# A mixture-of-experts and attention kernel whose on-chip buffers in the shared region begin 64 bytes lower

## The chip, the cores and the metric

The kernel runs on one core of one Trainium2 chip. The time is the device time of one execution in microseconds (us); lower is better. The figure that counts is the median over the timed executions.

## What is computed

The input x has 4 batches of 256 rows of 512 float32 values, so 1024 tokens in all. Three blocks are added onto it in turn: a mixture of experts, attention with one head of width 128, and the same mixture of experts again.

```python
def _L0_ffn_ref(x, W_gate, b_gate, W_e, b_e):          # E = 8 experts, 512 x 512 each
    logits = x @ W_gate + b_gate
    _, top_idx = jax.lax.top_k(logits, 2)
    y_all = jax.nn.relu(jnp.einsum('bsd,edh->bseh', x, W_e) + b_e)
    y = jnp.take_along_axis(y_all, top_idx[..., None], axis=2)
    return y.mean(axis=2)

x = x + 0.5 * ffn(layernorm(x))
x = x + attention(layernorm(x))      # d = 128, softmax over the 256 rows of the batch
x = x + 0.5 * ffn(layernorm(x))
```

## The kernel before

All work is laid out by hand: each engine has its own list of instructions, and semaphores join them. There is no scheduler and no planner; the order on each engine is the order of the code.

**An expert stage** (there are two, `f` = 0 and 1). The rows of x are normalised into `xn`, stored to DRAM by ACT's queue (L522), transposed on TensorE (L687), copied to `xt_gate` and multiplied by the gate weights (L700). VectorE picks two experts for each token and ranks them (`choose`, `split_rank`, `route`); TensorE turns marks and ranks into a list of tokens sorted by expert (L736, from `mark` and `row_hot`), which VectorE makes into the indices `place` and `tok` (L1085 to L1087, with `place_lo` as a temporary between two of these instructions). Then 23 tiles of 128 (token, expert) pairs follow, in `experts` of each engine:

- GpSimd gathers the tile's rows into `xg` by an indirect DMA (L439);
- TensorE transposes them, four blocks of 128x128 (L748), one tile ahead;
- ScalarE copies the result to `xt_hi` as float32r (L567), and VectorE writes the rest to `xt_lo` (L1100);
- TensorE multiplies: 12 matmuls of 512 columns into one PSUM buffer (L763), in three groups of four: xt_hi by whi, xt_hi by wlo, xt_lo by whi. The stationary operand is a 128-column slice (512 bytes in each partition) of `xt_hi` or `xt_lo`; the moving one is a 512-column slice (2048 bytes) of the float32r weights `whi` or `wlo`, its place being taken from the expert's number in a register;
- VectorE adds the bias (L1108), ScalarE applies the relu into `yrow` (L574), GpSimd scatters the rows to DRAM (L447).

```python
for rows, w in ((xt_hi, whi), (xt_hi, wlo), (xt_lo, whi)):
    if rows is xt_lo:
        pe.wait_ge(xt_made, made)
    for c in range(NC):
        last = pe.matmul(y_ps[t % 2][:], rows[:, t % 2, c * P:(c + 1) * P],
                         w[:, bass.ds(e * WE + c * H, H)],
                         start=(n == 0), stop=(n == 3 * NC - 1))
```

On TensorE a tile is the transposes of tile t+1, then the product of tile t. The first stage's 23 tiles run from about 60 to 134 us, the second's from 215 to 289 us.

**Attention** lies between them: for each batch q and k (L811, stationary `wqkv`, moving `xt_att`), v (L820, stationary `xt_att`, moving `wqkv`), scores (L829, both operands `qk`), transposed probabilities (L837), the mix (L845, stationary `v`, moving `pt`) and the output projection (L855, stationary `prob`, moving `wo`). These operands are plain float32, and each such matmul of the code appears as two instructions in the trace.

**Where the buffers lie.** `sb(...)` takes the next free bytes of every partition, in the order of the calls, each size rounded up to 32 bytes; an `ExitStack` that closes gives its bytes back, so that what follows lies over it. First come the large buffers, then the small ones, and behind these the shared region, in which three sets of buffers lie over each other. Byte addresses within a partition of the buffers that matter:

| buffer | read by TensorE as | before | past a multiple of 128 | after | past a multiple of 128 |
|---|---|---|---|---|---|
| `whi`, `wlo` | moving | 32896, 98432 | 0 | the same | 0 |
| `be_bc`, `wqkv`, `wo` | moving or stationary | 163968, 180352, 186496 | 0 | the same | 0 |
| `ident`, `before`, `ones` | moving or stationary | 193504, 194016, 194272 | 96 | the same | 96 |
| `xn`, `xg` | stationary | 196544 | 64 | 196480 | 0 |
| `xt_hi` | stationary | 202688 | 64 | 202624 | 0 |
| `xt_gate` | moving | 204736 | 64 | 204672 | 0 |
| `xt_lo` | stationary | 206784 | 64 | 206720 | 0 |
| `xt_att`, `xn_more` | both; stationary | 208832 | 64 | 208768 | 0 |
| `qk`, `v`, `prob`, `pt`, `ones_row` | both | 212928 and on | 64 | 64 lower | 0 |
| `mark` | moving (bf16) | 219008 | 0 | 218944 | 64 |
| `row_hot` | stationary (bf16) | 221472 | 32 | 221408 | 96 |
| `ypre`, `yrow`, `z_rows`, `z_last` | not read by TensorE | 210880 and on | 64 | 64 lower | 0 |
| `z_mid` | not read by TensorE | 180352 | 0 | the same | 0 |

Of the kernel before, what the change touches and what calls it, by code (L numbers as in the profile page):

```python
# [5 lines left out]
P = 128  # L6
# [12 lines left out]
def macaron_kernel(nc, x_in, w_qkv, b_qkv, w_o, b_o, w_gate, b_gate, w_e, b_e, out):  # L19
# [22 lines left out]
    NS = T * TOP_K // P + E - 1  # L42
# [11 lines left out]
    with ExitStack() as ctx:  # L54
        def sb(name, shape, dt=F32, at=ctx):
            return at.enter_context(nc.sbuf_tensor(name, shape, dt))
# [56 lines left out]
        rank_u = sb("rank_u", [P, J], U32)  # L113
        slot_r = sb("slot_r", [P, J], U32)
        rank_t = sb("rank_t", [P, J], U32)
        place_lo = sb("place_lo", [P, NS])
        place = sb("place", [P, NS], U32)
        tok = sb("tok", [P, NS], U32)
        eid_f = sb("eid_f", [1, NS])
# [10 lines left out]

        with ExitStack() as shared:
            xn = sb("xn", [P, XN, H], at=shared)
            xt_gate = sb("xt_gate", [P, NC, S], at=shared)
            with ExitStack() as part:
                xn_more = sb("xn_more", [P, NT - XN, H], at=part)
                ones_row = sb("ones_row", [1, P], at=part)
                in_tile = sb("in_tile", [P, J, NS], at=part)
                mark = sb("mark", [P, 2, J, NS], BF16, at=part)  # L140
                above = sb("above", [P, E, NT], at=part)
                passed = sb("passed", [1, NS, E], at=part)

                row_hot = sb("row_hot", [P, J, P], BF16, at=part)
                picked = sb("picked", [P, NT, TOP_K, E], at=part)
                start_t = sb("start_t", [P, J], at=part)
                slot_t = sb("slot_t", [P, J], at=part)
            with ExitStack() as part:
                xt_att = sb("xt_att", [P, NC, S], at=part)  # L150
                qk = sb("qk", [P, 2, S], at=part)
                v_ring = [sb(f"v{i}", [P, TB, D], at=part) for i in range(2)]
                prob = sb("prob", [P, TB, S], at=part)
                pt = sb("pt", [P, TB, S], at=part)
                ot = prob[:, 0, :]
                z_rows = sb("z_rows", [P, ZB, TOP_K, H], at=part)
# [1105 lines left out]
```

## Time and profile before

| | |
|---|---|
| median of 3 executions | 308.17 us (308.06 to 309.02) |
| the profiled execution | 310.12 us, of which its span (first to last instruction) is 308.4 us |
| busy: TensorE matmul, VectorE, GpSimd, ScalarE | 250.2, 182.6, 148.7, 98.5 us |
| busy: TensorE weight loads | 183.7 us |
| mean granted clock of TensorE | 0.88 of full speed |

The profile lists, for one execution, every instruction with its start and its length. Matmuls overlap: the length of one holds its way through the array, so the pace of a run of matmuls is read from the starts, or from the length of the run less the length of one.
### The profile page before, as it was taken

To read this page: it belongs to the slowest core of one execution; us is meant where nothing else is said; L and a number is where in the kernel's file an instruction comes from. 1 tells how busy PE (TensorE), PEld (TensorE's weight loads), DVE (VectorE), ACT (ScalarE), POOL (GpSimd) and SP (SyncE) were. 2 spreads that over 40 slices of the span, in tenths; PEclk is the share of its full clock that TensorE was granted. 3 is DMA by queue.
4 is the path that set the end of the run, shared out by engine and by line. 5 is a ranking of instruction groups with operands and counts; after the bars stand their busy time and mean duration, and the time that the engine had idled before them with its cause. 6 is when DMAs were issued, how large, how long until landed. Compare 5 with 4: busy or idle time off the path is not lost. (4 is left out here: it accounts for less than half of the span.)

```text
span 308.4 us, 4811 instructions
## 1 busy us (share of the span) xinstructions
PE 250.2 (81%) x1271; PEld 183.7 (60%) x1272; DVE 182.6 (59%) x387; ACT 98.5 (32%) x177; POOL 148.7 (48%) x152
## 2 busy tenths in 40 slices
PE   6828717799999999976999996639999999999500
PEld 2404403488888888844878774314888888888300
DVE  3999999534444443477778657783344344443691
ACT  0654805123323324211324534211223323324100
POOL 4482682636566565324954500005366566563450
PEclk9575755999999999997999998956999999999955
DMA  7996820584444434624130111103354434345892
GB/s 251 382 403 206 315 83 0 145 272 161 145 162 143 131 130 160 198 68 141 67 136 2 68 70 57 56 26 102 104 167 156 150 129 152 123 159 201 268 344 94
DMA packets 22434, 47.24 MB, mean 153 GB/s; under 512 B 4237, under 2 KB 4877, under 8 KB 22417
## 3 DMA queue, kind: packets, MB, share of 16 engines
q0 software_dynamic: 7360, 20.46, 20.6%
q1 hardware_dynamic: 12208, 22.35, 20.5%
q10 hardware_dynamic: 2850, 4.23, 3.7%
q8 instruction: 8, 0.13, 0.2%
q14 instruction: 8, 0.07, 0.1%
HBM read 32.34 MB, written 18.35 MB: 164 GB/s over the span
## 5 line engine op out<-in xcount | busy, mean ns | idle before, releaser
L447 POOL DMA_INDIRECT z_dram<-yrow,place x46 | 46.8, 1017 | 59.8 <-ACT yrow L574 50.3
L1100 DVE TENSOR_TENSOR xt_lo<-tp_ps,xt_hi 128x512 fp32r<-128x512 f32 x46 | 31.8, 692 | 57.6 <-ACT xt_hi L567 56.4
L439 POOL DMA_INDIRECT xg<-xn_dram,tok x46 | 46.4, 1009 | 33.7 <-DVE tok L1087 18.7
L574 ACT ACTIVATE yrow<-ypre 128x512 f32<-128x512 f32 x46 | 29.1, 632 | 100.7 <-DVE ypre L1108 62.1
L567 ACT ACTIVATE xt_hi<-tp_ps 128x512 fp32r<-128x512 f32 x46 | 26.8, 582 | 11.8 <-PE tp_ps L748 11.8
L748 PE MATMUL tp_ps<-ident,xg 128*128 128x128 f32 x184 | 28.2, 277 | 2.0 <-DMA xg<-xn_dram,tok 1.6
L432 POOL TENSOR_TENSOR rstd<-var_eps,neg_half 128x2 f32<-128x2 f32 x12 | 9.4, 786 | 42.1 <-DVE var_eps L953 39.9
L1108 DVE TENSOR_TENSOR ypre<-y_ps,be_bc 128x512 f32<-128x512 f32 x24 | 16.6, 692 | 21.8 <-PE y_ps L763 21.8
L748 PEld LDWEIGHTS tp_ps<-ident,xg 128*128 128x128 f32 x184 | 22.9, 141 | 10.1 <-DMA xg<-xn_dram,tok 2.6
L763 PE MATMUL y_ps<-whi,xt_hi 128*128 x96 | 28.1, 415 | 0.7 <-issue 0.7
L763 PE MATMUL y_ps<-whi,xt_lo 128*128 x96 | 26.3, 396 | 0.0
L763 PE MATMUL y_ps<-wlo,xt_hi 128*128 x96 | 26.3, 395 | 0.0
L763 PE MATMUL qk_ps<-whi,xt_hi 128*128 x88 | 25.9, 416 | 0.0
L308 POOL TENSOR_TENSOR wlo<-raw,whi 128x1024 fp32r<-128x1024 f32 x8 | 21.1, 2649 | 9.7 <-ACT whi L517 9.7
L763 PE MATMUL qk_ps<-whi,xt_lo 128*128 x88 | 24.1, 396 | 0.0
L763 PE MATMUL qk_ps<-wlo,xt_hi 128*128 x88 | 24.1, 396 | 0.0
L1108 DVE TENSOR_TENSOR ypre<-qk_ps,be_bc 128x512 f32<-128x512 f32 x22 | 15.2, 691 | 13.9 <-PE qk_ps L763 11.9
L763 PEld LDWEIGHTS y_ps<-whi,xt_lo 128*128 128x128 f32 x96 | 18.0, 188 | 4.4
L763 PEld LDWEIGHTS y_ps<-wlo,xt_hi 128*128 128x128 f32 x96 | 18.0, 188 | 4.3
L687 PE MATMUL tp_ps<-ident,xn 128*128 128x128 f32 x80 | 13.6, 327 | 8.2 <-issue 4.8
L667 PE MATMUL rk_ps<-ones 128*128 128x512 bf16 x52 | 17.3, 494 | 2.4 <-POOL neg_half L403 2.4
L763 PEld LDWEIGHTS qk_ps<-whi,xt_lo 128*128 128x128 f32 x88 | 16.5, 188 | 4.0
(138 smaller groups left out, 395.7 us busy)
## 6 DMA issues: line engine op xcount, KB each, us to landing
raw<-in_L_ffn_W_e_dram SPq DMA_DIRECT2D x16, 512.0 KB, 6.3
z_rows<-z_dram SPq DMA_DIRECT2D x8, 512.0 KB, 3.8
xn_dram<-xn ACTq DMA_DIRECT2D x12, 256.0 KB, 2.2
x<-in_L_attn_x_dram SPq DMA_DIRECT2D x4, 512.0 KB, 5.7
z_last<-z_dram SPq DMA_DIRECT2D x4, 512.0 KB, 5.9
out_dram<-x SPq DMA_DIRECT2D x8, 256.0 KB, 3.7
xn_dram<-xn_more ACTq DMA_DIRECT2D x4, 256.0 KB, 2.7
z_rows<-z_dram SPq DMA_DIRECT2D x4, 256.0 KB, 2.8
```

What stands on the lines that cost most here:

```text
L308: eng.tensor_tensor(half(wlo, n), half(raw, n), half(whi, n).bitcast(F32), ALU.subtract).then_inc(done, 1)
L432: pool.tensor_tensor(rstd[:, s:s + TB], var_eps[:, s:s + TB], neg_half[:], ALU.pow).then_inc(rstd_made, 1)
L439: pool.indirect_dma_start(out=xg[:, t % XG, :], out_offset=None, in_=xn_dram[f][:, :], in_offset=bass.IndirectOffsetOnAxis(ap=tok[:, t:t + ...
L447: pool.indirect_dma_start(out=z_dram[f][:, :], out_offset=bass.IndirectOffsetOnAxis(ap=place[:, t:t + 1], axis=0), in_=yrow[:, t % YB, :], ...
L567: act.activation(xt_hi[:, t % 2, :], tp_ps[(n0 + t) % 2][:], ACT.Copy).then_inc(tp_copied, 1)
L574: act.activation(yrow[:, t % YB, :], ypre[:, t % 2, :], ACT.Relu, scale=HALF_MEAN).then_inc(yrow_made, 1)
L667: pe.matmul(bank[:], ones[:], ones[:].unsqueeze(1).broadcast_to([P, 4, P]), start=True, stop=True)
L687: last = pe.transpose(tp_ps[n % 2][:, c * P:(c + 1) * P], xn_at(m)[:, c * P:(c + 1) * P], ident[:])
L748: last = pe.transpose(tp_ps[(n0 + t) % 2][:, c * P:(c + 1) * P], xg[:, t % XG, c * P:(c + 1) * P], ident[:])
L763: last = pe.matmul(y_ps[t % 2][:], rows[:, t % 2, c * P:(c + 1) * P], w[:, bass.ds(e * WE + c * H, H)], start=(n == 0), stop=(n == 3 * NC ...
L1100: dve.tensor_tensor(xt_lo[:, t % 2, :], tp_ps[(n0 + t) % 2][:], xt_hi[:, t % 2, :].bitcast(F32), ALU.subtract).then_inc(xt_made, 1)
L1108: dve.tensor_tensor(ypre[:, t % 2, :], y_ps[t % 2][:], be_bc[:, bass.ds(e * H, H)], ALU.add).then_inc(ypre_made, 1)
```

## The change

`place_lo` (23 float32, 96 bytes with rounding) moves out of the row of small buffers into the shared region, behind `picked`. A buffer `gap` of 32 bytes, used by nothing, is put in front of the shared region. So the small buffers from `place` to `pinv` begin 96 bytes lower, and everything in the shared region 64 bytes lower, but for `start_t` and `slot_t`, which lie behind `place_lo` and begin 32 bytes higher. No instruction is added, removed or put elsewhere on any engine; only addresses change.

```diff
         rank_t = sb("rank_t", [P, J], U32)
-        place_lo = sb("place_lo", [P, NS])
         place = sb("place", [P, NS], U32)
...
+
+        gap = sb("gap", [P, 8])
         with ExitStack() as shared:
             xn = sb("xn", [P, XN, H], at=shared)
             xt_gate = sb("xt_gate", [P, NC, S], at=shared)
...
                 picked = sb("picked", [P, NT, TOP_K, E], at=part)
+                place_lo = sb("place_lo", [P, NS], at=part)
                 start_t = sb("start_t", [P, J], at=part)
```

## Rows read from the trace of the kernel before

**Rows 1.** Busy time by stretch; us, busy (instructions) of each engine, clock, DMA share, GB/s.
```profile
core 0: us, PE busy (x) PEld busy (x) DVE busy (x) ACT busy (x) POOL busy (x), PEclk, DMA share, GB/s
60.00:120.00 60.00, 60.00 (x296) 49.13 (x297) 24.89 (x36) 20.24 (x37) 34.51 (x35) 1.00 0.50 163
...
142.00:204.00 62.00, 54.55 (x324) 40.85 (x321) 45.81 (x129) 21.63 (x52) 22.02 (x20) 0.91 0.19 69
...
213.80:290.00 76.20, 74.67 (x365) 60.57 (x364) 31.85 (x47) 25.32 (x46) 41.65 (x42) 1.00 0.49 160
```

**Rows 2.** The chain that ended last, second expert stage: start us, us, what.
```profile
218.29 0.44 PE tp_ps L748 x4
218.72 2.80 PE qk_ps L763 x12
...
283.09 0.44 PE tp_ps L748 x4
283.52 2.80 PE qk_ps L763 x12
```

**Rows 3.** Timeline of TensorE, one tile of the second stage: start us, us.
```profile
241.16 1.18 PE L763 MATMUL y_ps<-whi,xt_hi 128*128 x4
242.18 1.10 PE L763 MATMUL y_ps<-wlo,xt_hi 128*128 x4
243.11 1.10 PE L763 MATMUL y_ps<-whi,xt_lo 128*128 x4
244.04 0.60 PE L748 MATMUL tp_ps<-ident,xg 128*128 128x128 f32 x4
244.40 0.48 PE L763 MATMUL qk_ps<-whi,xt_hi 128*128 x1
```

**Rows 4.** Timeline of TensorE, other matmuls; last two: length in ns of one.
```profile
133.61 2.76 PE L667 MATMUL rk_ps<-ones 128*128 128x512 bf16 x12
...
146.02 2.32 PE L811 MATMUL qk_ps<-xt_att,wqkv 128*128 128x256 f32 x10
...
150.84 1.03 PE L829 MATMUL sp_ps<-qk 128*128 128x256 f32 x4
...
157.58 1.03 PE L845 MATMUL sp_ps<-pt,v 128*128 128x256 f32 x4
...
L811 PE MATMUL qk_ps<-xt_att,wqkv x32: 379/379/792, 143.8 to 155.1; 128*128 128x256 f32 x32
...
L667 PE MATMUL v_ps<-ones 128*128 128x512 bf16 x3 | 0.8, 379 | 0.0
```

**Rows 5.** Weight loads of four lines: ns min/median/max, first and last start.
```profile
L811 PEld LDWEIGHTS qk_ps<-xt_att,wqkv x9: 190/190/190, 146.0 to 147.8; 128*128 128x128 f32 x9
...
L820 PEld LDWEIGHTS v_ps<-wqkv,xt_att x15: 190/192/192, 148.2 to 149.7; 128*128 128x128 f32 x15
...
L829 PEld LDWEIGHTS sp_ps<-qk x12: 190/190/192, 150.7 to 173.3; 128*128 128x128 f32 x12
...
L763 PEld LDWEIGHTS y_ps<-wlo,xt_hi x36: 188/188/188, 222.5 to 275.0; 128*128 128x128 f32 x36
```

**Rows 6.** Groups by line on VectorE: busy us, mean ns | idle before.
```profile
L1139 DVE TENSOR_TENSOR x<-x,z_last 128x512 f32<-128x512 f32 x2 | 1.4, 680 | 0.0
...
L1139 DVE TENSOR_TENSOR x<-x,z_mid 128x512 f32<-128x512 f32 x1 | 0.7, 677 | 0.0
```

**Rows 7.** The token list's matmuls, second stage; in brackets the idle time before.
```profile
207.67 0.88 PE L736 MATMUL g_ps<-mark,row_hot 128*128 128x46 bf16 x16 [3.23 <-ACT mark L556]
```

**Rows 8.** DMA issues by line (KB each, median us to landing), and one of TensorE's waits (us, times, longest).
```profile
z_rows<-z_dram SPq DMA_DIRECT2D x8, 512.0 KB, 3.8
...
z_last<-z_dram SPq DMA_DIRECT2D x4, 512.0 KB, 5.9
...
z_mid<-z_dram SPq DMA_DIRECT2D x2, 512.0 KB, 6.3
...
PE tp_ps L748 <- DMA xg<-xn_dram,tok: 1.6, 2, 1.2
```

## The prediction

> **What bounds the kernel now.** I read the busy time by stretch first. In both expert stages the matmul row is full, 60.00 of 60 us and 74.67 of 76.20 us, at granted clock 1.00, while VectorE, ScalarE and GpSimd are busy for at most 34.51 of 60 and 41.65 of 76.20 us [rows 1]. In the attention stretch TensorE has 54.55 of 62 us. Overlapping matmuls count as busy, so I went on to the chain that ended last: over the second stage it is nothing but TensorE, 2.80 us of product and 0.44 us of transposes, over and over [rows 2]. Between the product at 218.72 and the one at 283.52 lie 20 tiles, so 64.80 / 20 = 3.240 us a tile. The first stage's 23 tiles, from about 60 us to the warm-up matmuls at 133.61 [rows 4], go at the same 3.2 us. With 23 tiles in each stage there are 22 steps from tile to tile in each, 44 in all, and two last products of 2.80 us: 44 x 3.24 + 2 x 2.80 = 148.2 us, about half the kernel, go at the pace of these matmuls. A nanosecond on each is 46 x 12 = 552 ns of the whole.
>
> Then the timeline of one tile gives that pace [rows 3]. From 242.18 to 244.04 eight matmuls start, so 1.86 / 8 = 0.2325 us each. The first four take 241.16 to 242.18, 1.02 us, because the first weight change behind the transposes is slower: with three gaps at 0.2325 the first is 0.32 us. Transposes and the step back take the remaining 0.36 us.
>
> Is 0.2325 the full pace? The runs beside it say no [rows 4]. Twelve bf16 matmuls of 512 columns take 2.76 us; less the length of the last, 0.38, that is 2.38 / 11 = 0.216 us each. Ten instructions of the float32 q and k projection take 2.32 us, so (2.32 - 0.38) / 9 = 0.216. An expert matmul pays 0.0165 us over that. This excess is the only thing in the trace on which the start of a buffer could plausibly act at scale, and it is what I price. (A lesser change than 0.3%, 0.9 us, or 1.7 ns on each of the 552 matmuls, can't be told from none.)
>
> **The change, part by part.** No instruction is added, removed or moved, on any engine or queue; the same waits end in the same order. What is left is whether a transfer or a read runs at another pace from its new address.
>
> *Stationary operands of the experts* (`xt_hi`, `xt_lo`, from 64 past a multiple of 128 to 0). No row has a float32r product with an aligned stationary operand. The bound below is the full pace of 0.216: eleven gaps a tile lose 0.0165 us each, 0.18 us, and over 46 tiles 8.3 us. The bound above is the same excess once more, 8.3 us slower. The nearest rows are the float32 matmuls, whose weight loads differ in alignment alone as far as I can tell: from aligned `wqkv` 190 ns each, from `xt_att` at 64 past 192, from `qk` at 64 past 190 [rows 5]. In the experts' own load, from 64 past, the figure is 188. So a load from 64 past costs at most 2 ns more, and even that is not uniform. I take 0.
>
> *Moving operands* (`xt_att`, `qk`, `pt`, `xt_gate`; the experts' `whi` and `wlo` begin on a multiple already and stay). The q and k projection streams `xt_att` from 64 past and runs at 0.216, the very pace of the bf16 run, so nothing is to be gained. Gain 0; nothing in the row excludes a loss, but an aligned stream that is slower than an unaligned one has no row for it.
>
> *Transposes* (stationary `xg`, `xn`). Four, with the step back to the product, take 244.04 to 244.40, 0.36 us [rows 3], beside `ident`, which stays 96 past. I have no aligned pair; the 2 ns above would give 8 ns a tile, 0.4 us in all. I take 0.
>
> *The token list* goes the other way: `mark` leaves a multiple of 128 and `row_hot` stays off one. Its sixteen matmuls take 0.88 us in each stage [rows 7]; ten per cent of that, twice, is 0.2 us. I take 0.
>
> *Other engines.* VectorE adds 512 columns from `z_last` (64 past) in 680 ns and from `z_mid` (a multiple of 128) in 677 [rows 6]: 3 ns, on a few instructions of the tail. These engines are not the bound in the expert stages, and in attention and the tail the number of such instructions is some dozens: 0.1 us at most. 0.
>
> *Transfers.* Loads of 512 KB land after 3.8 us in `z_rows`, 5.9 us in `z_last` (both 64 past), 6.3 us in aligned `z_mid` [rows 8]. The aligned one is no faster; what differs is how busy the queues are. TensorE waits for a gather just twice, 1.6 us in all. 0. Here a page says otherwise: the Trainium skill, DMA: Bandwidth & Descriptors, How a descriptor splits into AXI transactions, has a transfer begin at the 256-byte boundary below its start and pay for the unused bytes. The moved buffers go from 192 to 128 past such a boundary, which by that page is 68 beats in place of 70 for a 2048-byte row, an estimate of 3%; with a handful of transfers of 4 to 6 us on the path the sum would be about 0.5 us lower by it, still inside what can't be told.
>
> The sum is 0. The profiled execution took 310.12 us with a span of 308.4, which is 1.95 us above the median of 308.17; I apply the change to the median and forecast 308.2.
>
> A page speaks against the change altogether: the Trainium skill, SBUF — State Buffer, Specifications, gives 16 bytes as the unit of a line, and 64 is a multiple of it. By that page both addresses are alike, as in rows 5; no row here shows what the 0.0165 us of the expert matmuls is, and that is the hole in this argument.
>
> **The rivals.**
>
> *A. The excess goes away.* The weight load reads beside the full-rate float32r stream, and the two hinder each other only because the load begins in mid-block. For it: the excess shows only where 4-byte columns stream at full rate beside a load from 64 past, and is the same in every tile, so it is of structure and not of traffic. Against: rows 5. Price 8.3 us: 299.9. TensorE stays the bound, as GpSimd has 41.65 us in 76.20.
>
> *B. A part of it goes.* A slice of 512 bytes from 64 past touches five blocks of 128 bytes, an aligned one four. If the excess is paid by the block, a fifth of it goes: 3.3 ns x 552 = 1.8 us, so 306.4. With the transposes' 0.4 us it is 306.0. A half gives 4.1 us, 304.
>
> *C. Slower: both streams now begin alike.* Today the stationary slices lie 64 bytes off the weights' phase; afterwards both begin on a multiple of 128, and may meet in the same part of the memory. For it: the runs in which both operands lie on the same offset take 1.03 us for four [rows 4], so (1.03 - 0.38) / 3 = 0.217, against 0.216 where they differ. For float32r I take the effect four times over, 4 ns: 552 x 4 = 2.2 us, 310.4. It decides from 1.7 ns a matmul. Against: one nanosecond is near the rounding, and these runs follow directly on shorter matmuls.
>
> *D. The change doesn't reach what is slow.* The excess may belong to the moving stream, which is aligned already, or to the side where the results are written. Then nothing happens and the time is 308.2, as forecast.
>
> **How the numbers follow.** No effect above 0.3%, D with it: 0.48. A: 0.15. B in its various sizes: 0.23. C: 0.14. So faster 0.38, same 0.48, slower 0.14. The likeliest case alone spans 307.3 to 309.1. The range from 303.5 to 310.6 takes in it, B and most of C, and leaves out A and the far end of C.
>
> **What would show it.** If I am right, the tile period in the chain stays 3.24 us, eight matmuls of a tile start in 1.86 us, and the expert weight loads stay at 188 ns. A shows as 0.216 a matmul and a period near 3.06; B as a period of 3.14 to 3.21; C as a period of 3.29. A change of time with the period unmoved would mean that a term which I set to 0 (attention, the tail, a transfer) is the one that counts, and each has its stretch in the busy times. I am wrong if the period moves by over 0.02 us either way.

## The result and the profile after

| | before | after |
|---|---|---|
| median of 22 executions each | 308.64 us (307.84 to 311.00) | 307.52 us (305.61 to 310.31) |
| after / before | | 0.9954 [0.9935, 0.9973] |
| profiled execution, its span | 310.12 us, 308.4 us | 305.61 us, 303.9 us |
| busy: TensorE matmul, weight loads | 250.2, 183.7 us | 249.2, 182.9 us |
| mean granted clock | 0.88 | 0.915 |

By the ratio the changed kernel is faster by 0.46%, 1.4 us, with an interval of 0.8 to 2.0 us; the two medians lie 1.1 us apart. The forecast was no change that can be told.

The chain that ended last, second expert stage of the changed kernel, beside [rows 2]; start us, us, what:

```profile
216.23 2.78 PE qk_ps L765 x12
219.01 0.44 PE tp_ps L750 x4
219.45 2.75 PE y_ps L765 x12
...
277.11 2.75 PE y_ps L765 x12
279.86 0.44 PE tp_ps L750 x4
280.30 2.77 PE qk_ps L765 x12
```

The form is the same, nothing but TensorE. The products read 2.75 and 2.78 us in turn where each read 2.80. From the product at 216.23 to the one at 280.30 lie 20 tiles: 64.07 / 20 = 3.204 us a tile, against 3.240. With one more digit, over all steps of both stages, it is 3.2404 before and 3.2036 after, so 0.037 us less a tile, and over 44 steps 44 x 0.037 = 1.6 us.

The timeline of TensorE, two tiles of the second stage of the changed kernel, beside [rows 3]; start us, us:

```profile
251.24 1.18 PE L765 MATMUL y_ps<-whi,xt_hi 128*128 x4
252.25 1.07 PE L765 MATMUL y_ps<-wlo,xt_hi 128*128 x4
253.16 1.07 PE L765 MATMUL y_ps<-whi,xt_lo 128*128 x4
254.08 0.60 PE L750 MATMUL tp_ps<-ident,xg 128*128 128x128 f32 x4
254.43 1.18 PE L765 MATMUL qk_ps<-whi,xt_hi 128*128 x4
255.45 1.08 PE L765 MATMUL qk_ps<-wlo,xt_hi 128*128 x4
256.37 1.09 PE L765 MATMUL qk_ps<-whi,xt_lo 128*128 x4
```

Eight matmuls now start in 254.08 - 252.25 = 1.83 us in the first of the two tiles; in [rows 3] it was 1.86. In the second tile four start in 256.37 - 255.45 = 0.92 us, against 0.93. The transposes and the step back take 254.43 - 254.08 = 0.35 us as before, and the first group keeps its 1.01 to 1.02 us. So it is the gaps between product matmuls that shrink. Single starts give them in ns, to within 1 (the median tile; the first gap is the one behind the transposes, the last leads from the twelfth product matmul to the next transposes):

```
before          320 231 229 236 231 236 231 236 230 236 231 238
after, one tile 316 235 229 232 231 227 226 227 227 226 227 233
after, the next 314 235 233 236 224 231 236 228 233 231 226 235
```

Before, matmuls start about 231 and 236 ns apart in turn, and nearly all tiles are alike (39 of the 42 steps between tiles are 3.240 us). Now one tile has gaps of 226 to 227 from its sixth on (period 3.189 us), and the next has gaps of 224 to 236 throughout (3.217 us). None reaches the 216 ns of the full pace. Counted from 0, the faster tile is the odd one in the first stage and the even one in the second, so it goes with neither a PSUM buffer nor a half of `xt_hi`. That a tile inherits its pattern from what ran ahead of it would fit this; no run tests it.

The weight loads of the changed kernel, ns min/median/max, first and last start, beside [rows 5]:

```profile
L765 PEld LDWEIGHTS y_ps<-wlo,xt_hi x40: 187/188/188, 220.0 to 278.3; 128*128 128x128 f32 x40
```

A load is as long as before. The pace changed and the load's length did not.

Busy time by stretch of the changed kernel, cut where its stages begin and end; us, busy (instructions) of each engine, clock, DMA share, GB/s:

```profile
0.00:58.50 58.50, 38.77 (x170) 17.02 (x171) 50.28 (x118) 25.17 (x34) 31.48 (x40) 0.82 0.65 230
58.50:131.50 73.00, 72.98 (x361) 60.10 (x362) 30.43 (x44) 24.35 (x44) 40.07 (x41) 1.00 0.50 163
131.50:212.70 81.20, 64.42 (x382) 45.84 (x379) 57.80 (x167) 23.58 (x56) 30.03 (x28) 0.89 0.22 75
212.70:285.80 73.10, 73.01 (x360) 59.98 (x360) 30.64 (x45) 24.54 (x44) 40.18 (x42) 1.00 0.48 158
285.80:303.90 18.10, 0.00 (x0) 0.00 (x0) 12.39 (x14) 0.63 (x1) 5.72 (x5) 0.61 0.66 232
```

Each stage is still full of TensorE at clock 1.00. From the first product matmul's start to the last one's, the parts of the two profiled executions are:

| us | lead-in | stage 1 | between | stage 2 | tail |
|---|---|---|---|---|---|
| before | 59.87 | 73.50 | 81.86 | 73.49 | 19.63 |
| after | 58.52 | 72.60 | 81.66 | 72.62 | 18.45 |
| changed kernel with the old addresses (first experiment) | 58.82 | 73.51 | 81.89 | 75.05 | 19.03 |

The profiled executions differ by 4.5 us, the medians by 1.1. Only 0.90 + 0.87 = 1.8 us of the 4.5 is in the stages. The lead-in and the tail gave the rest, and they vary from execution to execution at the same addresses: the third row has a short lead-in as well. Whoever explains all of the 4.5 us explains noise.

### The profile page after: what moved, and what is told of

Its sections match the earlier page's. It is cut to its first block and busy times, and to the rows that moved or that the text cites. A ratio compares the mean times of both kernels' runs of the same rounds, so it can differ in the third digit from the quotient of the medians.

```text
span 303.9 us, 4811 instructions
## 1 busy us (share of the span) xinstructions
PE 249.2 (82%) x1271; PEld 182.9 (60%) x1272; DVE 181.5 (60%) x387; ACT 98.3 (32%) x177; POOL 147.5 (49%) x152
## 5 line engine op out<-in xcount | busy, mean ns | idle before, releaser
L310 POOL TENSOR_TENSOR wlo<-raw,whi 128x1024 fp32r<-128x1024 f32 x8 | 19.8, 2495 | 10.5 <-ACT whi L519 10.5
L669 PE MATMUL rk_ps<-ones 128*128 128x512 bf16 x52 | 18.3, 517 | 2.4 <-POOL neg_half L405 2.4
L765 PEld LDWEIGHTS qk_ps<-wlo,xt_hi 128*128 128x128 f32 x88 | 16.5, 188 | 3.8
```

The source lines that it names most:

```text
L310: eng.tensor_tensor(half(wlo, n), half(raw, n), half(whi, n).bitcast(F32), ALU.subtract).then_inc(done, 1)
L669: pe.matmul(bank[:], ones[:], ones[:].unsqueeze(1).broadcast_to([P, 4, P]), start=True, stop=True)
```

## The experiments

In all of them the period is the mean distance between tiles in full-clock stretches of both stages. In two profiled executions of one kernel it came out alike to 0.002 us (3.204 twice, 3.189 and 3.191), while the total time varies by 3 to 4 us between executions. So a run without an interval is judged by its period, and its time is given for completeness. "Distance" is the start of `xt_hi` and `xt_lo` less the start of `whi` and `wlo`, modulo 256. It is 64 before and 0 after. `xg`, which the transposes read, moves with the two in most runs: its own distance from the weights is 64 before, 0 after, and is named where it differs from theirs. All diffs are against the changed kernel unless said otherwise. Where the shared region had to move further down, `excl` and `used` (128 bytes together) went into the part behind `place_lo`; that move, written out once below, is called "the move of excl and used".

### Back to the old addresses

```diff
-        gap = sb("gap", [P, 8])
+        gap = sb("gap", [P, 24])
```

> The changed kernel with gap of 96 bytes in place of 32: everything in the shared region begins 64 past a multiple of 128 again, place_lo stays where the change put it. The changed kernel ran tile periods of 3.189 and 3.217 us in turn (mean 3.203) where before had 3.240, and gaps of 226 to 227 ns where before had 231 and 236. Theory 1 (the addresses in the shared region do it): the period is 3.240 again, gaps 231/236 in turn, time equal to before within 0.3%. Rival (the place of place_lo or of the small buffers does it): the period stays 3.203, time 0.5% under before.

Measured: 309.34 us, ratio 1.0006 [0.998, 1.0032]. The chain, second stage:

```profile
222.06 0.44 PE tp_ps L750 x4
222.50 2.81 PE y_ps L765 x12
...
283.63 0.44 PE tp_ps L750 x4
```

19 tiles in 283.63 - 222.06 = 61.57 us: 3.241, with the gaps of 231 and 236 ns again. Everything else of the change (the place of `place_lo`, the small buffers 96 bytes lower) leaves the period as it was; the start of the shared region sets it.

### Two places off a multiple of 64

```diff
-        gap = sb("gap", [P, 8])
+        gap = sb("gap", [P, 16])
```

> Gap of 64 bytes: the shared region begins 32 past a multiple of 128. Theory 1a (the number of 128-byte blocks that a 512-byte slice touches: five from anywhere but 0): 3.240 as before. Theory 1b (the phase of the weight load's reads against the moving stream's, whatever the blocks): a third value, neither 3.203 nor 3.240, or one of the two by chance. Theory 1c (64-byte blocks): between a multiple of 64, so worse than both, over 3.240.

Measured: 308.04 us, 0.9968 [0.9938, 0.9998], period 3.228.

```diff
-        gap = sb("gap", [P, 8])
```

> No gap: the shared region begins 96 past a multiple of 128. Theory 1a: 3.240. Theory 1b: a fourth value. Theory 1c: the same as 32 past, over 3.240.

Measured: 308.17 us, 0.9967 [0.9937, 0.9997], period 3.222. Both lie between before and after. In the periods a third and a half of the gain remain, with the buffers on no multiple of 64, so something finer than "begins on a block or not" is at work.

### The weights moved along

```diff
         x = sb("x", ...)
+        pad = sb("pad", [P, 16])
```

> The changed kernel with 64 bytes behind x: whi, wlo, wqkv, wo and everything after begin 64 past a multiple of 128, the shared region too. So the distance between the stationary slices and the moving ones is that of the changed kernel, and no operand of TensorE is aligned. Theory 1a (alignment of the stationary operand for itself): 3.240. Theory 1b (the distance of the two counts): 3.203. If the moving operand's own alignment counts as well: over 3.240.

Measured: 307.33 us, 0.9959 [0.9927, 0.9992]. The chain, second stage:

```profile
216.54 0.44 PE tp_ps L751 x4
219.75 0.44 PE tp_ps L751 x4
...
280.61 0.44 PE tp_ps L751 x4
```

(280.61 - 216.54) / 20 = 3.204, gap for gap the changed kernel, although no operand of an expert matmul begins on a multiple of 128 any more: all lie 64 past one. What the two kernels share is the distance, 0.

### 128 bytes lower

```diff
-        excl = sb("excl", [P, E])
...
-        used = sb("used", [1, YB, -(-NS // YB)])
...
                 place_lo = sb("place_lo", [P, NS], at=part)
+                excl = sb("excl", [P, E], at=part)
+                used = sb("used", [1, YB, -(-NS // YB)], at=part)
```

> The changed kernel with excl and used moved behind place_lo as well: the shared region begins 128 bytes lower than in the changed kernel, so at the same place past a multiple of 128. The runs so far: distance of the stationary slices from the moving ones, modulo 128, of 0: mean period 3.204 us (with both at 0 and with both at 64), 32: 3.228, 64: 3.240, 96: 3.222. Theory 1b with a pattern that repeats every 128 bytes: 3.189 and 3.217 in turn, mean 3.204. If the pattern is longer than 128 bytes: another value. If it repeats every 128: time 0.4 to 0.5% under before.

Measured: 307.97 us, 0.9982 [0.9959, 1.0005]. The chain, second stage:

```profile
219.85 0.44 PE tp_ps L750 x4
220.28 2.78 PE y_ps L765 x12
...
281.14 0.44 PE tp_ps L750 x4
```

61.29 / 19 = 3.226, mean of both stages 3.227. Every stationary operand of the stage still begins on a multiple of 128, and in the period two thirds of the gain are gone. A multiple of 128 is not the condition.

### The slices alone, and xt_lo alone

The move of excl and used, and:

```diff
-        gap = sb("gap", [P, 8])
+        gap = sb("gap", [P, 24])
...
+                pad_z = sb("pad_z", [P, 16], at=part)
...
+            pad_g = sb("pad_g", [P, 16], at=shared)
             xt_hi = ...
```

> xt_hi and xt_lo at 0 past a multiple of 128 as in the changed kernel, while xg, xn, xt_gate, xt_att, qk, v, prob and pt are at 64 as before. Theory: only the float32r products are touched, so the mean period is 3.20 to 3.21 us (the transposes' first load, which runs beside the last product's stream, may keep its 2 to 5 ns) and the time is that of the changed kernel, 0.4 to 0.5% under before. Rival (attention or the transposes carry part of the gain): period over 3.215, or the time within 0.2% of before.

Measured: 306.31 us in four executions, 0.993 [0.9904, 0.9956]. The chain, second stage:

```profile
215.94 0.44 PE tp_ps L752 x4
219.16 0.44 PE tp_ps L752 x4
...
280.35 0.44 PE tp_ps L752 x4
```

64.41 / 20 = 3.221, mean 3.219, over the 3.215 that the expectation left to its rival. Every tile now has, to 1 ns a gap, the slower of the two patterns of the changed kernel. `xt_hi` and `xt_lo` lie just as there; of what TensorE reads in the stage only `xg`, the transposes' operand, lies elsewhere. So its place seems to help decide in which of two patterns the product behind it runs. It is not the place of before, though: `xg` is 64 past a multiple of 128 as there, but its distance from the weights is 192 here and was 64 there. So no run moves the slices alone and leaves `xg` at its old distance. The low time is not explained by the period, which gives 44 x 0.021 = 0.9 us; with four executions I draw nothing from it.

With `pad_h` between `xt_hi` and `xt_lo` in place of `pad_g`, `xt_lo` alone has distance 0, and `xt_hi` has 192 as `xg` does:

```diff
-            pad_g = sb("pad_g", [P, 16], at=shared)
             xt_hi = ...
+            pad_h = sb("pad_h", [P, 16], at=shared)
```

> Only xt_lo at 0 past a multiple of 128; xt_hi, xg and the rest at 64. Four of a product's twelve weight loads come from xt_lo. If each load has its price by itself: the four gaps during which xt_lo's slices load fall to 226 or 227 ns and the others stay at 231 and 236: period about 3.240 - 4 x 0.007 = 3.213. If the price hangs on the pattern of all loads: the gaps of the xt_hi part change too.

Measured: one execution, 307.98 us; period 3.200. Only 4 of the 12 matmuls have `xt_lo` as their operand, and yet the whole gain is there, with every tile alike. From the run before to this one `xt_hi` alone moves, from 0 to 192, and the period goes from 3.219 to 3.200: the place of the slices counts by itself. The expectation, though, took `xt_hi` to be where it was before; it is 64 past a multiple of 128 as there, but at distance 192 and not 64, so this run can't tell whether each load has its own price. Distance 0 is nothing special for `xt_hi`, which sent me to 192 for all.

### Slices 16 bytes on

The move of excl and used, a `pad_z` of 40 floats in front of `z_rows`, the two buffers padded by 32 and 8 floats, the slices beginning 4 floats in:

```diff
-            xt_hi = sb("xt_hi", [P, 2, H], F32R, at=shared)
-            xt_lo = sb("xt_lo", [P, 2, H], F32R, at=shared)
+            xt_hi_buf = sb("xt_hi_buf", [P, 2 * H + 32], F32R, at=shared)
+            xt_hi = xt_hi_buf[:, 4:4 + 2 * H].rearrange("p (t h) -> p t h", t=2)
+            xt_lo_buf = sb("xt_lo_buf", [P, 2 * H + 8], F32R, at=shared)
+            xt_lo = xt_lo_buf[:, 4:4 + 2 * H].rearrange("p (t h) -> p t h", t=2)
```

> xt_hi and xt_lo 16 bytes past a multiple of 128, the weights at 0. If 16 bytes is the unit and all starts on it are alike: 3.204 us. If the phase counts in steps of 16: between 3.204 (distance 0) and 3.228 (distance 32), about 3.215. If 32 bytes is the unit and a slice that begins in the middle of it reads one more: above 3.228.

Measured: one execution, 308.29 us; period 3.247, the longest of all. The distances came out mixed, 144 for `xt_hi` and 16 for `xt_lo`, so it tells only that the pace can be worse than before too.

### The weights 256 bytes higher

```diff
+        iota_r = sb("iota_r", [P, P], BF16)
         x = sb("x", ...)
...
-        iota_r = sb("iota_r", [P, P], BF16)
```

> The changed kernel with iota_r (256 bytes) put in front of x's successor, so that whi, wlo and all up to it begin 256 bytes higher, the shared region where the changed kernel has it. Distance of the stationary from the moving start, modulo 512: 256 in the changed kernel (3.204 us), 128 in e5 (3.227), 320 in before (3.240); here 0. If the pattern repeats every 256 bytes: 3.189 and 3.217 in turn, mean 3.204, gap for gap. If not: another value, and 512 or more is the period.

Measured: one execution, 306.23 us. The chain, second stage:

```profile
216.37 0.44 PE tp_ps L750 x4
219.59 0.44 PE tp_ps L750 x4
...
280.44 0.44 PE tp_ps L750 x4
```

64.07 / 20 = 3.204, with tiles of 3.189 and 3.217 in turn as in the changed kernel. Between distances 256 and 0 the pattern repeats; between 0 and 128 it does not, by the run further up.

### Distance 192, from two sides

The move of excl and used, and `gap` of 24: all stationary operands at 64 past a multiple of 128, as before the change, but 64 bytes under the new place.

```diff
-        gap = sb("gap", [P, 8])
+        gap = sb("gap", [P, 24])
```

> Shared region 64 bytes under the changed kernel's: every stationary operand is 64 past a multiple of 128, as in before, at a distance of 192 modulo 256 (or 512) from the moving ones. Theory of the title (a start on a multiple of 128 is what counts): 3.240 us as in before. Theory of the distance: e7 had xt_hi at this distance and ran at 3.200, so 3.19 to 3.21 us and a time 0.4 to 0.6% under before, with nothing aligned.

Measured: 307.72 us, 0.9959 [0.9927, 0.999]. The chain, second stage:

```profile
219.34 0.44 PE tp_ps L750 x4
219.78 2.77 PE y_ps L765 x12
...
280.27 0.44 PE tp_ps L750 x4
```

60.93 / 19 = 3.207 in this stage and 3.187 in the first; the mean of 3.199 takes in the first two tiles of each stage, which are longer. This ends the reading by alignment: neither `xt_hi`, `xt_lo` nor `xg` begins on a multiple of 128, and the gain is whole.

The same distance with the shared region as in the changed kernel and the weights 64 higher (again the move of excl and used, and `gap` of 24, since `pad` pushes the rest up):

```diff
         x = sb("x", ...)
+        pad = sb("pad", [P, 16])
...
-        gap = sb("gap", [P, 8])
+        gap = sb("gap", [P, 24])
```

> The weights 64 bytes higher, the shared region where the changed kernel has it: the stationary slices on a multiple of 128, the moving ones 64 past, distance 192 as in e10. If only the distance counts: the period of e10 gap for gap, whatever it is. If alignment of the stationary slices counts by itself: nearer to the changed kernel's 3.204.

Measured: one execution, 307.23 us. The chain, second stage:

```profile
219.75 0.44 PE tp_ps L751 x4
220.19 2.75 PE y_ps L766 x12
...
280.30 0.44 PE tp_ps L751 x4
```

60.55 / 19 = 3.187 here, 3.207 in the first stage, mean 3.200. These are the two patterns of the run before, with the stages exchanged. Both operands lie 64 bytes apart between the two layouts, only the distance is common, and the mean period is too. So the same distance can give 3.187 or 3.207, and which of them a stage gets isn't settled by the distances alone; a difference of 0.02 us between two layouts can be such a choice.

### Is it the adding up in PSUM?

```diff
-                                             start=(n == 0), stop=(n == 3 * NC - 1))
+                                             start=True, stop=True)
```

> The changed kernel in which every one of a product's twelve matmuls starts its own sum (the products are not added up, so the expert outputs are those of the last matmul alone; all instructions and addresses are the changed kernel's). If the excess over 0.216 us belongs to the addition into PSUM: the gaps fall to 216 ns and the period to about 3.07 us. If it belongs to the reads of the operands: 3.204 us as in the changed kernel.

Measured: one execution, 308.17 us. The chain, second stage:

```profile
218.23 2.78 PE qk_ps L765 x12
221.01 0.44 PE tp_ps L750 x4
221.45 2.75 PE y_ps L765 x12
```

2.78 and 2.75 us as in the changed kernel, period 3.204, the same gaps. Tiles of 3.189 and 3.217 us come in turn as before. Whether the result overwrites or is added makes no difference, so the excess is not in the adding up. That the results' write itself plays a part is not excluded.

### Distances 160 and 96

The move of excl and used, and:

```diff
-        gap = sb("gap", [P, 8])
+        gap = sb("gap", [P, 16])
```

> The shared region 96 bytes under the changed kernel's. Distance of the stationary slices from the moving ones modulo 256: 160, 32 bytes from that of e5 (128: 3.227 us) and 32 from that of e10 (192: 3.199). If the price changes gradually with the distance: about 3.21. If it goes by steps of 64 bytes: a start off a multiple of 64 is no better than 3.22, as 224 (3.222) and 32 (3.228) were beside 192 (3.199) and 0 (3.204).

Measured: one execution, 308.31 us; period 3.234.

```diff
-        gap = sb("gap", [P, 8])
+        gap = sb("gap", [P, 32])
```

> The shared region 96 bytes above the changed kernel's: distance 96, between 64 (3.240 us) and 128 (3.227). Gradual: 3.235. Steps of 64 bytes with a price for starting off them: 3.24 or more.

Measured: one execution, 307.73 us; period 3.236. Both stay near the old pace.

### Fewer columns for each load

Against the kernel before, so that the last 128 columns of every expert's output are not computed:

```diff
-                            last = pe.matmul(y_ps[t % 2][:], rows[:, t % 2, c * P:(c + 1) * P],
-                                             w[:, bass.ds(e * WE + c * H, H)],
+                            last = pe.matmul(y_ps[t % 2][:, 0:3 * P], rows[:, t % 2, c * P:(c + 1) * P],
+                                             w[:, bass.ds(e * WE + c * H, 3 * P)],
```

> The kernel before (distance 64) with 384 columns streamed in each expert matmul in place of 512; the last 128 columns of each expert output are left uncomputed. The load of the next stationary slice stays as it is. Full pace for 384 columns, by the 216 ns for 512 of which 213 are in proportion to the columns: 162.5 ns. If the excess of 17.5 ns is paid once for each load: gaps of 180 ns in the mean. If it is in proportion to the columns streamed: 175.6. If it were a cost of the transition between float32r matmuls that has nothing to do with reads it would also be 180, which this run can't tell from the first.

Measured: one execution, 314.82 us beside 309.15 of the kernel before. The timeline of TensorE, first stage (the idle time before an instruction in brackets):

```profile
91.96 0.96 PE L763 MATMUL y_ps<-whi,xt_hi 128*128 x4 [0.18 <-issue]
92.76 0.85 PE L763 MATMUL y_ps<-wlo,xt_hi 128*128 x4
93.46 0.86 PE L763 MATMUL y_ps<-whi,xt_lo 128*128 x4
94.16 0.60 PE L748 MATMUL tp_ps<-ident,xg 128*128 128x128 f32 x4
94.90 0.44 PE L763 MATMUL qk_ps<-whi,xt_hi 128*128 x1
```

Eight matmuls start in 94.16 - 92.76 = 1.40 us, 175 ns each. Three quarters of 216 is 162, an estimate of the full pace; the excess is then some 13 ns, against 12.4 if it goes with the columns and 16.5 to 18 if it were a fixed price of each load. It leans to the first, but the pattern over distance may be another one for 384 columns, so it settles nothing.

The side effect is worth more: a quarter less work made this execution 5.7 us slower. The tile shown takes 2.94 us, from 91.96 to 94.90, but the steps from tile to tile now vary from 2.54 to 5.10 us, because TensorE waits. The waits are for ScalarE's copy into `xt_hi` (us in total, times, longest), of which the kernel before has none:

```profile
PE y_ps L763 <- ACT xt_hi L567: 9.4, 7, 2.2
PE qk_ps L763 <- ACT xt_hi L567: 5.9, 4, 2.0
```

The clock is not what slows the first stage. From 60 to 128 us it is 1.00 in both kernels; first the kernel before, then this one, columns as in the busy times above:

```profile
60.00:128.00 68.00, 68.00 (x337) 55.67 (x337) 28.47 (x42) 22.48 (x41) 38.52 (x39) 1.00 0.50 160
```

```profile
60.00:128.00 68.00, 56.17 (x323) 50.41 (x322) 26.52 (x39) 21.34 (x38) 36.64 (x38) 1.00 0.49 154
```

In the same time 323 matmul instructions run where there were 337; the first 20 tiles take 127.11 - 59.23 = 67.9 us, against 64.8. Only later does the clock fall too, to a mean of 0.95 from 215 to 289 us, and adds to it. What holds ScalarE's copy back this run doesn't settle.

### The best distance found

The move of excl and used, `gap` of 24, `pad_z`, and both operands in one buffer, so that they lie 16 bytes lower than in the changed kernel:

```diff
-            xt_hi = sb("xt_hi", [P, 2, H], F32R, at=shared)
-            xt_lo = sb("xt_lo", [P, 2, H], F32R, at=shared)
+            xt = sb("xt", [P, 4 * H + 16], F32R, at=shared)
+            xt_hi = xt[:, 12:12 + 2 * H].rearrange("p (t h) -> p t h", t=2)
+            xt_lo = xt[:, 12 + 2 * H:12 + 4 * H].rearrange("p (t h) -> p t h", t=2)
```

> xt_hi and xt_lo in one buffer, both 16 bytes under the changed kernel's places: distance 240. e8 had them 16 past at mixed distances (144 and 16) and ran at 3.247. If a start off a multiple of 32 or 64 bytes costs by itself: about 3.24 again. If only the neighbourhood in distance counts: between 224 (3.222) and 0 (3.204), 3.21.

Measured: one execution, 308.41 us. The chain, second stage:

```profile
221.39 0.43 PE tp_ps L752 x4
221.82 2.74 PE y_ps L767 x12
...
281.97 0.44 PE tp_ps L752 x4
```

60.58 / 19 = 3.188, mean 3.189. These are not the tiles of the changed kernel: three kinds follow each other, of 3.178, 3.192 and 3.198 us, and inside them most gaps are 226 to 229 ns. `xg` lies at distance 192 here, so against the changed kernel two things differ. Then the same kernel, timed beside the changed one on one chip:

> The kernel of e16 (distance 240) again, timed. Its period was 3.189 us in the mean against 3.240 of before: 44 x 0.051 = 2.3 us, so 0.7% under before (306.5 to 307), and 44 x 0.015 = 0.7 us, 0.2%, under the changed kernel, which is at the edge of what these rounds can tell. Rival (only the period moves, the rest of the kernel gives it back): time within 0.3% of before.

> The changed kernel, timed beside e17 on the same chip. Period 3.189 and 3.217 in turn as before; time 0.4 to 0.5% under before and 0.2% over e17. If the order of the two is the other way round by over 0.3%, something other than the tile period sets their times.

Measured: 307.39 us, 0.9962 [0.9938, 0.9987], period 3.191, against 307.52 us, 0.9954 [0.9931, 0.9978], period 3.204. By the period the first should win by 44 x 0.013 to 0.015 = 0.6 us; the medians have 0.1, the ratios the other sign, and the intervals overlap almost wholly. Both beat the kernel before. Whether distance 240 beats 0 can't be told at this noise. One source of noise shows in the busy times of the second stage's first 3.5 us, first of the kernel at distance 240, then of the changed one (columns as above):

```profile
213.50:217.00 3.50, 3.47 (x11) 2.74 (x11) 0.69 (x1) 0.60 (x1) 0.95 (x1) 0.60 0.54 150
```

```profile
213.50:217.00 3.50, 3.50 (x17) 2.94 (x18) 1.06 (x3) 0.38 (x1) 0.94 (x1) 1.00 0.56 150
```

At clock 0.60 eleven matmuls start in the time of seventeen. The first product of the second stage sometimes runs at the lower clock, in the first experiment too (75.05 us for the stage in the table above), and the stage is then 1.2 to 1.6 us longer than the first one. That is about as much as the whole change gave. Both profiled executions at distance 240 had it, and neither of the changed kernel; four executions are too few to say whether the layout has a part in it.

### The map

| distance modulo 256 | 0 | 32 | 64 | 96 | 128 | 160 | 192 | 224 | 240 |
|---|---|---|---|---|---|---|---|---|---|
| period, us | 3.204 | 3.228 | 3.240 | 3.236 | 3.227 | 3.234 | 3.199 | 3.222 | 3.189 |
| 44 periods less than before, us | 1.6 | 0.5 | 0 | 0.2 | 0.6 | 0.3 | 1.8 | 0.8 | 2.2 |

(Distance 0 with `xg` at 192 gave 3.219, and distance 192 gives 3.187 in one stage and 3.207 in the other.) Better around 192 to 0, worse around 32 to 160, and not smooth. `xg` moved along with the slices in all columns but 240, where it stood at 192, so the map is one of both operands' places. The order among 0, 192 and 240 is not shown by it.

## Why the prediction was wrong, point by point

**What bounds the kernel** was right. TensorE holds both stages, the period decides, the full pace is 0.216, and the excess of 0.0165 us a matmul is what the addresses act on. The length of the transitions and the number of steps (44) held too. By the prediction's own test, a period that moves by over 0.02 us, it was wrong: the period moved by 0.037.

**The stationary operands of the experts: "I take 0"** is the step that failed. The term measured 3.2404 - 3.2036 = 0.037 us a tile, 1.6 us in all. Its ground was the length of weight loads [rows 5]. That row can't hold what I asked of it. The loads are 187 to 188 ns before and after, and the excess is not in their length but in the gaps between matmuls. And the loads that I called different "in alignment alone" stand beside float32 matmuls, which run at 0.216 to 0.217 at the places that the rows show and so have no excess to lose. No row of the trace of before held a second float32r pace; the honest step was to leave the term open between its bounds, not to set it to 0 by a likeness.

**The moving operands, transposes, token list, other engines: 0** held as far as the traces can tell. The stretch between the two stages, with attention and the token list in it, took 81.66 us in the changed kernel, and 81.86 and 81.89 at the old addresses. In the changed kernel VectorE's shortest additions from `z_mid` and `z_last` take 678 and 684 ns; before they took 677 from both. The transposes with the step back stay at 0.35 to 0.36 us. Only in one way was their operand not worth 0: with `xg` alone elsewhere the period went from 3.204 to 3.219, 0.7 us over 44 steps, though in the gaps of the product and not in the transposes. The attention's scores still take 1.03 us for four:

```profile
148.57 1.03 PE L831 MATMUL sp_ps<-qk 128*128 128x256 f32 x4
```

**The transfers: 0**, or an estimate of 0.5 us by the Trainium skill, DMA: Bandwidth & Descriptors, How a descriptor splits into AXI transactions, isn't settled by the total. The stages take 1.8 us of the two profiled spans, the medians differ by 1.1, and nothing systematic is left over; but 0.5 us is under what the lead-in and the tail vary by.

**The page that spoke against the change** is the Trainium skill, SBUF — State Buffer, Specifications, with a line of 16 bytes. That 64 bytes should therefore do nothing was my inference, and the measurement overrules it. The two addresses both begin such a line, and a tile takes 3.240 us from one and 3.204 from the other. I let that page and [rows 5] support each other, though neither had seen this case.

**The rivals.** B, a part of the excess goes, is what happened, and near its size: 1.8 us forecast, a period of 3.14 to 3.21 as its mark, 1.6 us and 3.204 measured. The size is luck, as its mechanism is refuted: with stationary slices at 64 past a multiple the period is 3.199 or 3.204 when the distance is 192 or 0, and with all of them on a multiple it is 3.227 when the distance is 128. C named the right quantity, the offset between the two streams, and gave it the wrong sign; "both begin alike" is better than 64 bytes apart. A, 299.9 us, did not come: the mean gap never fell below some 228 ns, 12 over the full pace. Its claim that TensorE stays the bound may also have been too sure: with 384 columns, where a tile without waits takes 2.54 us, waits appeared. Whether they would at A's 3.06 isn't shown. D fell with the period, and the first experiment ties the period to the addresses.

**The chances.** Faster had 0.38 and same 0.48, from a total in which the open term was closed by [rows 5]. With the term left open, the two rivals that move it weigh more than the case that doesn't. The range held the time, since B lay in it; that is no merit of the argument.

**What is shown and what isn't.** Shown: the pace of these matmuls depends on where the operands start relative to the weights, modulo 256 in the one case tried (distance 256 against 0), and moving the weights instead of the rest gives the same; alignment to 128 decides nothing by itself. The slices count by themselves: `xt_hi` alone, moved from 0 to 192, took the period from 3.219 to 3.200. Not separated: how much of the change's own gain belongs to the slices and how much to `xg`, which went along in it. With the slices in place `xg` was worth 0.016 us of the 0.037, measured against distance 192 and not against its old 64. And the state in which a stage begins seems to matter, as the two layouts at 192 exchange their stages. Two streams read beside each other, which meet more or less often, fit all of it. But no run stopped the loads beside the stream, and none halved a load, so that this is how the 10 to 20 ns come about was only argued.

## What to carry to other kernels

When an engine's instructions run slower than the same instructions elsewhere in the trace, look at the spacing of their starts, not at their lengths, and leave the cost open until a run has the same data type and rate. Where float32r matmuls with a fresh weight load each are the bound, try the distance between stationary and moving buffers in steps of 16 or 32 bytes (here 3.189 to 3.247 us a tile), and don't stop at the first "aligned" layout. To judge an effect below 1%, compare the period inside the stage: it repeated to 0.002 us where the total varied by 3 to 4. A gain in the period need not arrive in the total: 3.189 against 3.204 could not be told there.

## What the runs showed of the hardware

- The float32r matmuls of 512 columns start 224 to 243 ns apart, each with a weight load beside it (the first step behind the transposes takes some 312 to 321), where bf16 and plain float32 instructions start 216 apart. The byte offsets of the operands relative to each other move the period of a tile of twelve between 3.189 and 3.247 us.
- The tiles of a stage fall into patterns that repeat: two in turn at distance 0 (3.189 and 3.217 us) and at 128 (3.218 and 3.235), three in turn at 240 (3.178, 3.192, 3.198), and one for a whole stage at 192 (3.187 in one stage, 3.207 in the other, exchanged between two layouts of the same distance). With `xg` elsewhere at distance 0 every tile takes 3.220 us.
- Less work for TensorE made the kernel slower in one execution: at 384 columns it waits 15.3 us for ScalarE's copies that it never waited for at 512, and the time was 314.82 us beside 309.15. The clock, 1.00 in the first 20 tiles of both, is not what slowed them.
